# Moving additions, long exponentials, a reciprocal and mask-and-mix work to other quarters of a unit in a two-layer state-space block

## The chip, the cores and the metric

One core of a Trainium2 chip. The metric is the device time of one execution in microseconds (us), less is better.

## The reference, cut to what matters

Four sequences of 512 tokens, 512 features. A layer norm with a modulation per sequence, a Mamba2-style scan, a gated residual, a second layer norm and a linear layer with a binarized weight. The scan is the part that matters here:

```python
xBCzA = einsum('bld,ed->ble', h, in_proj_w)        # x, B, C, z and A for each token
xBC = silu(conv(xBC) + bias)                       # 4 taps, by channel
dt = softplus(A_log)                               # 64 heads
x_in = x / dt
y = ssd_chunk_scan(x_in * dt, -dt, B, C, CHUNK)    # exp(cumulative sums of -dt), within and between chunks
yf = y + D * x_in                                  # needs D / dt: the reciprocal
out = einsum('bld,ed->ble', yf * silu(z + z_bias), out_proj_w)
```

Within a chunk the scan computes, for each head, C·B products times exp(sum differences) below the diagonal, times x; between chunks it carries a state.

## The kernel before, in words

Three stages follow each other, and overlap at the seams: a first part (norms, modulation, transposed activations, dt and its sums), the main loop, and a tail (output projection, second norm, linear layer). Every float32 product with a weight is made of three products of high and low parts, so a low part is a subtraction on GpSimd or VectorE.

The main loop has 16 steps (four pairs of head groups, four sequences each). A step projects six tiles of 128 channels by 512 tokens (types t0 and t1: x; t2: B; t3: C; t4 and t5: the gate z) and is cut into 4 **units** of 128 tokens (two chunks of 64); so there are 64 units. Iteration `v` of the loop runs from -2 to 63, and each engine has its own written-out order for the four **quarters** `sl` = 0 to 3 of an iteration. Semaphores alone tie the engines together; each engine executes its list strictly in order. In iteration v:

- **TensorE** (`tensor`, L1214): in quarter 0 `diagonal(v)` (64 matmuls, L1292, which need the mixed decays of unit v), `offdiagonal(v)` (L1265), `states(v+1)` (L1278), `gram(v+1)` (L1305); then three half tiles of projection (L1234, six matmuls each) in quarters 1 to 3, `turn_x(v+2)` (L1245) in quarter 1 and `turn_b(v+2)` (L1254) in quarter 3. Pieces of the next weights (L1322) are transposed at some slots 4v and 4v+3 (`W_AT`, L972); then `turn_x` waits until ScalarE has copied the piece of quarter 0 (L1357), because both use one PSUM bank.
- **ScalarE** (`scalar`, L1378), in each quarter: copies of a weight piece (L1437, L1438), `linear` of a finished tile (L1386), `spread(v+2)` in quarter 2 (L1418), `copy_b(v+2)` in quarter 3 (L1423), `tanh` (L1393), and last the exponentials of unit u = v+2: three short ones per head (L1403) in quarter 0, the long one of 512 columns (L1410, `exponent`) in quarter 1, three short ones in quarter 2 and two in quarter 3. `exponent` waits for `taken`, which GpSimd's additions raise.
- **GpSimd** (`gpsimd`, L1628): `fade` (L1647), low parts of weight pieces (L1679), `weigh(v+2)` (L1637, after `spread`), `skip` in one iteration of four (L1658, after its broadcast load `load_skips`), `gate_out` (L1672) and `sum_up` (L1665) at a step's seam, and `less_sums(v+3)` (L1688): one addition of 512 columns on the sums of unit v+3, after their load `load_decays` has landed.
- **VectorE** (`vector`, L1489): in quarter 1 `update(v+1, 0)` (L1571, L1568) and `collect(v)` (L1553 to L1556); in quarter 2 `mask(v+1)` (L1530), `update(v+1, 1)` and the two `mix` of unit v+1 (L1538), which need both exponentials of that unit; in each quarter the `silu` (L1521) and after it the three taps (L1500) of the tiles that are due. By the tables of lags (L961 to L963) a step's taps fall into quarters 0 and 3 alone, and quarter 1 has one silu, that of the t1 tile, in a step's first unit; quarter 2 has none.
- **SyncE** (`sync`, L1083) issues all DMAs in one order: `load_decays(v+4)` after `diagonal(v)`, `load_scales`, `store`, `load_skips`, weights.

dt of sequences 2 and 3 (the second half, `pb` = 1) is finished while the loop is already running: its reciprocal and product (`skips`, L635, 512 columns each) run on VectorE at iteration 4, quarter 3, and `store_skips(1)` on SyncE at v = 5. In the first part GpSimd's order is low parts 8 to 11 (L423), `less_sums` 0 and 1, low parts 12 to 15, `chunk_starts(1)`, and the zeroing of `Xp` (L469), for which ScalarE waits before it enters the loop (L1447).

## Time and profile before

| | |
|---|---|
| median of 3 runs | 661.71 us (656.8 to 664.96) |
| the profiled execution | 666.12 us, its span 664.4 us |
| TensorE busy | 589.9 us (89%) |
| VectorE busy | 522.6 us (79%) |
| ScalarE busy | 467.3 us (70%) |
| GpSimd busy | 416.2 us (63%) |
| mean granted TensorE clock | 0.978 |

A busy share is an average over three stages. "Busy" of TensorE is the union of its matmuls' times. The profile's "L" numbers are lines of the kernel before. `sums` and `m_M` are the two buffers that hold the decays of even and odd pairs of units, `pair` is the PSUM pair of the scan, `bank` the banks of the projection.

### The profile page before, as it was taken

The page shows a single profiled execution, that of the slowest core. Times are in us where ns is not written, and L with a number is a line of the kernel's source. Part 1 is how long each engine was busy: PE and PEld are TensorE (multiplying, and loading weights), DVE is VectorE, ACT ScalarE, POOL GpSimd, SP SyncE. Part 2 cuts the span into 40 slices and gives each one's busy share as a digit, 9 for nine tenths or more (in the row PEclk, how much of TensorE's full clock was granted, in tenths as well). Part 3 has the DMA queues.
Part 4 walks back from the last instruction along what each step waited for, and adds up shares of the span by engine and source line. Part 5 has one row for each costly group of instructions (what it writes and reads, how often), then busy time and mean ns, then how long its engine had stood idle before and what let it go on. Part 6 is the DMA issues. An engine that isn't in the chain of part 4 may idle for free.

```text
span 664.4 us, 21396 instructions
## 1 busy us (share of the span) xinstructions
PE 589.9 (89%) x8225; PEld 461.7 (69%) x8225; DVE 522.6 (79%) x991; ACT 467.3 (70%) x1290; POOL 416.2 (63%) x474
## 2 busy tenths in 40 slices
PE   3789779879899999989999988999987899999995
PEld 2456567657677777767777766877865667888884
DVE  5798699858688897888888976798888476687766
ACT  1888668647779677878777884878988427656565
POOL 2774424538576674875856865677787656766652
PEclk9899799989999999999999997999999999999999
DMA  8747243663854654767365396866849814444411
GB/s 289 221 156 207 74 121 96 168 165 105 193 144 117 175 165 120 172 145 186 110 181 174 112 199 182 182 140 134 194 136 239 261 54 141 151 132 127 127 47 65
DMA packets 64413, 101.48 MB, mean 153 GB/s; under 512 B 12884, under 2 KB 30324, under 8 KB 63800
## 3 DMA queue, kind: packets, MB, share of 16 engines
q1 hardware_dynamic: 64312, 100.11, 55.4%
q8 instruction: 66, 1.08, 0.8%
q14 instruction: 35, 0.29, 0.2%
HBM read 85.91 MB, written 14.18 MB: 151 GB/s over the span
## 4 chain that ended last, share of the span: by engine, by line
PE 52%; DVE 13%; issue 9%; POOL 8%; ACT 7%; DMA 6%; SPq 5%; DVEq 0%; POOLq 0%; ACTq 0%
PE bank L1234 23%; PE bank L2029 12%; DVE m_cv L1500 5%; PE pair L1292 5%; PE bank L2060 4%; ACT m_cv L1386 2%; PE pair L1265 2%; PE bank L1322 2%; POOL h_lo L423 2%; POOL m_t L1672 2%; DMA p_wa_raw<-in_L_attn_in_proj_w_dram 1%; DMA m_dd<-dd_scratch 1%; PE bank L1245 1%; PE pair L1278 1%; DVE sums L1538 1%
## 5 line engine op out<-in xcount | busy, mean ns | idle before, releaser
L1234 PE MATMUL bank<-h_hi,w_hi 128*128 128x512 f32 x384 | 170.5, 444 | 2.1 <-issue 2.1
L1500 DVE SCALAR_TENSOR_TENSOR m_cv<-bank,gpc,m_cv 128x511 f32<-128x511 f32 (+2 forms) x192 | 143.3, 747 | 33.1 <-ACT m_cv L1386 28.5
L1234 PE MATMUL bank<-h_hi,w_lo 128*128 128x512 f32 x384 | 154.3, 402 | 0.0
L1234 PE MATMUL bank<-h_lo,w_hi 128*128 128x512 f32 x384 | 153.4, 399 | 0.1
L1647 POOL TENSOR_TENSOR m_S<-m_S,m_cd 128x128 f32<-128x128 f32 x96 | 40.1, 418 | 86.5 <-DVE m_S L1571 49.8
L1386 ACT ACTIVATE m_cv<-bank,gpc 128x512 f32<-128x512 f32 x96 | 71.6, 746 | 26.2 <-PE bank L1234 26.1
L1234 PEld LDWEIGHTS bank<-h_hi,w_hi 128*128 128x128 f32 x384 | 73.9, 193 | 21.6 <-issue 3.6
L1234 PEld LDWEIGHTS bank<-h_hi,w_lo 128*128 128x128 f32 x384 | 73.7, 192 | 17.4 <-issue 0.3
L1234 PEld LDWEIGHTS bank<-h_lo,w_hi 128*128 128x128 f32 x384 | 74.4, 194 | 9.3
L1403 ACT ACTIVATE sums<-sums,less 128x64 f32<-128x64 f32 x256 | 71.0, 342 | 5.0 <-POOL m_Xp L469 4.0
L1403 ACT ACTIVATE m_M<-m_M,less 128x64 f32<-128x64 f32 x256 | 70.6, 349 | 0.8 <-DMA m_M<-a_scratch 0.8
L1637 POOL TENSOR_TENSOR m_Xw<-m_Xp,wend 128x256 f32<-128x256 f32 x64 | 39.9, 624 | 45.0 <-ACT m_Xp L1418 44.9
L1883 POOL TENSOR_TENSOR t_y_lo<-h_lo_place,t_y_hi 128x1024 fp32r<-128x1024 f32 x16 | 38.9, 2434 | 41.0 <-ACT t_y_hi L1829 36.4
L1393 ACT ACTIVATE bank<-m_cv 128x512 f32<-128x512 f32 x96 | 58.0, 604 | 4.9 <-DVE m_cv L1500 4.6
L2029 PE MATMUL bank<-h_hi,t_y_hi 128*128 128x512 f32 x128 | 51.6, 403 | 2.3 <-POOL t_y_lo L1883 2.3
L2029 PE MATMUL bank<-h_lo,t_y_hi 128*128 128x512 f32 x128 | 50.8, 397 | 1.0 <-issue 1.0
L2029 PE MATMUL bank<-h_hi,t_y_lo 128*128 128x512 f32 x128 | 50.7, 396 | 0.0
L1688 POOL TENSOR_TENSOR sums<-sums,less 128x512 f32<-128x512 f32 x32 | 33.4, 1045 | 26.3 <-DMA sums<-a_scratch 26.3
L1658 POOL TENSOR_TENSOR m_t<-m_xs,m_dd 128x512 f32<-128x512 f32 x32 | 40.6, 1292 | 7.3 <-DMA m_dd<-dd_scratch 6.7
L1292 PE MATMUL pair<-sums,m_Xp 64*32 64x64 f32 x2048 | 28.3, 225 | 16.4 <-DVE sums L1538 10.9
L1538 DVE SCALAR_TENSOR_TENSOR m_M<-m_M,pair 128x512 f32<-128x512 f32 x64 | 41.1, 682 | 2.1 <-DVE pair L1530 0.5
L1538 DVE SCALAR_TENSOR_TENSOR sums<-sums,pair 128x512 f32<-128x512 f32 x64 | 41.1, 684 | 0.0
(180 smaller groups left out, 1392.5 us busy)
## 6 DMA issues: line engine op xcount, KB each, us to landing
sums<-a_scratch SPq DMA_DIRECT2D x64, 256.0 KB, 5.2
m_M<-a_scratch SPq DMA_DIRECT2D x64, 256.0 KB, 5.6
m_ea<-ea_scratch SPq DMA_DIRECT2D x32, 256.0 KB
m_dd<-dd_scratch SPq DMA_DIRECT2D x32, 256.0 KB
y_scratch<-m_t SPq DMA_DIRECT2D x16, 512.0 KB, 3.4
h_lo_place<-y_scratch SPq DMA_DIRECT2D x16, 512.0 KB, 4.5
p_wm<-in_L_wmod_dram SPq DMA_DIRECT2D x6, 1024.0 KB, 7.4
m_wraw<-in_L_attn_in_proj_w_dram SPq DMA_DIRECT2D x18, 256.0 KB, 6.2
```

The costliest lines, as they stand in the source:

```text
L1234: ins = pe.matmul(A[k % 4][:, :], w[:, t, kc, :], h[:, n % NB, kc, :], start=(m == 0), stop=(m == 11))
L1292: ins = pe.matmul(YS[32 * j:32 * j + 32, c, q * Q:(q + 1) * Q], Xp[half, u % 2, HG * q + h, :], decays_of(u)[half, q, h * Q:(h + 1) * Q], ...
L1386: act.activation(cv[:, k % 3, :], A[k % 4][:, :], ACT.Identity, scale=scale, bias=bias).then_inc(lin_done, 1)
L1393: act.activation(A[k % 4][:, :], cv[:, k % 3, :], ACT.Tanh).then_inc(tanh_done, 1)
L1403: ins = act.activation(own, own, ACT.Exp, bias=s.less[:, gp, b, i, h:h + 1])
L1500: ins = dve.scalar_tensor_tensor(out=cv[:, k % 3, lag:], in0=A[k % 4][:, 0:L - lag], scalar=s.gpc[:, gp, o:o + 1], in1=cv[:, k % 3, lag:], ...
L1538: dve.scalar_tensor_tensor(out=m, in0=m, scalar=1.0, in1=g, op0=ALU.min, op1=ALU.mult).then_inc(m_done, 1)
L1637: pool.tensor_tensor(Xw[:, :, :].rearrange("p q (j e d) -> p (q j) e d", e=2, d=HD), src, w, ALU.mult).then_inc(xw_done, 1)
L1647: pool.tensor_tensor(S1[:, c, :].rearrange("p (h d) -> p h d", h=HG), S[:, (m - 1) % 4, :].rearrange("p (h d) -> p h d", h=HG), cd[:, b // ...
L1658: pool.tensor_tensor(t1[:, q, :], xs[:, n % 2, q, :], dd[:, q, :], ALU.mult).then_inc(t1_done, 1)
L1883: pool.tensor_tensor(y_lo[:, st.b % 2, :, :], yt_v(st.b), y_hi[:, st.b % 2, :, :].bitcast(F32), ALU.subtract).then_inc(ylo_done, 1)
L2029: ins = pe.matmul(OB[i][:, :], y[:, i, k, :], w[k], start=(k == 0 and m == 0), stop=(k == KI - 1 and m == 2))
```

## The change

The additions `less_sums` and the long exponential `exponent` are done one unit later: GpSimd adds on unit v+2 instead of v+3, ScalarE takes the long exponential of unit v+1 in quarter 0 instead of that of unit v+2 in quarter 1; the short ones of unit v+2 move from quarters 0, 2, 3 to 1, 2, 3. VectorE's mask, update and mixes of unit v+1 move from quarter 2 to quarter 1, ahead of quarter 1's silu. The reciprocal and its product are cut into four of 128 columns: the first half's all at their old place, the second half's one per iteration at v = 2 to 5; its store moves from v = 5 to v = 6. In the first part only one `less_sums` is left, and all low parts go ahead of it; of the four first loads of decays, the third goes behind the stores of the decays, the fourth to v = -1.

```diff
@@ store_skips
-        sp.wait_ge(a_skip, 2 * pb + 2)
+        sp.wait_ge(a_skip, 8 * pb + 8)
@@ first part, gpsimd
-        for n in range(8, 12):
+        for n in range(8, 16):
             low_part(n)
         less_sums(pool, 0)
-        less_sums(pool, 1)
-        for n in range(12, 16):
-            low_part(n)
         chunk_starts(1)
@@ skips
-        dt = s.chain[:, pb, 0, :]
-        dve.reciprocal(dt, dt).then_inc(a_skip, 1)
-        dve.wait_ge(a_skip, 2 * pb + 1)
-        dve.tensor_scalar(dt, dt, dcol[:, 0:1], None, ALU.mult).then_inc(a_skip, 1)
+        for k in these:
+            dt = s.chain[:, pb, 0, k * P:(k + 1) * P]
+            dve.reciprocal(dt, dt).then_inc(a_skip, 1)
+            dve.wait_ge(a_skip, 8 * pb + 2 * k + 1)
+            dve.tensor_scalar(dt, dt, dcol[:, 0:1], None, ALU.mult).then_inc(a_skip, 1)
@@ main part, sync
-            for u in range(4):
-                load_decays(u)
+            load_decays(0)
+            load_decays(1)
             start.store_decays(sp, 0)
             load_chunk_decays(0)
+            load_decays(2)
...
+                if v == -1:
+                    load_decays(3)
...
-                if v == 5:
+                if v == 6:
                     start.store_skips(sp, 1)
@@ main part, scalar
-                    if u < NU:
-                        if sl == 1:
-                            exponent(u)
-                        else:
-                            exponent_of_heads(u, *((0, 3), None, (3, 6), (6, 8))[sl])
+                    if sl == 0 and 0 <= v + 1 < NU:
+                        exponent(v + 1)
+                    if sl > 0 and u < NU:
+                        exponent_of_heads(u, *((0, 3), (3, 6), (6, 8))[sl - 1])
@@ main part, vector
-                        start.skips(dve, 0)
+                        start.skips(dve, 0, range(4))
...
-                    if sl == 2 and 0 <= v + 1 < NU:
+                    if sl == 1 and 0 <= v + 1 < NU:
                         mask(v + 1)
                         update(v + 1, 1)
                         mix(v + 1, 0)
...
-                    if (v, sl) == (4, 3):
-                        start.skips(dve, 1)
+                    if 2 <= v < 6 and sl == 3:
+                        start.skips(dve, 1, range(v - 2, v - 1))
@@ main part, gpsimd
-                if 2 <= v + 3 < NU:
-                    less_sums(pool, v + 3)
+                if 1 <= v + 2 < NU:
+                    less_sums(pool, v + 2)
```

## Rows read from the trace of the kernel before

**Rows 1.** Busy time in a stretch: us, then PE, PEld, DVE, ACT, POOL (x instructions), PEclk, DMA.
```profile
152.00:500.00 348.00, 326.54 (x5891) 258.37 (x5890) 289.63 (x583) 272.35 (x816) 241.84 (x304) 0.99 0.61 157
```
**Rows 2.** Waits from 140 to 500 us: us in total, times, longest us.
```profile
PE pair L1292 <- DVE sums L1538: 6.7, 11, 0.8
PE pair L1292 <- DVE m_M L1538: 3.1, 6, 1.0
...
ACT m_M L1410 <- POOL m_M L1688: 17.7, 12, 3.2
ACT sums L1410 <- POOL sums L1688: 15.7, 9, 8.3
```
**Rows 3.** TensorE in order of time: start us, us, instruction, [idle before <- what ended it].
```profile
216.23 0.85 PE L1292 MATMUL pair<-sums,m_Xp 64*32 64x64 f32 x64 [0.81 <-DVE sums L1538]
...
229.21 0.85 PE L1292 MATMUL pair<-m_M,m_Xp 64*32 64x64 f32 x64 [0.50 <-DVE m_M L1538]
```
**Rows 4.** VectorE in order of time, iterations 16 to 18.
```profile
213.69 0.68 DVE L1521 SCALAR_TENSOR_TENSOR m_xs<-bank,m_cv 128x512 f32<-128x512 f32 x1
...
214.69 1.28 DVE L1538 SCALAR_TENSOR_TENSOR sums<-sums,pair 128x512 f32<-128x512 f32 x2
...
222.87 0.69 DVE L1521 SCALAR_TENSOR_TENSOR m_gate<-bank,m_cv 128x512 f32<-128x512 f32 x1 [0.70 <-ACT bank L1393]
224.04 2.31 DVE L1500 SCALAR_TENSOR_TENSOR m_cv<-bank,gpc,m_cv 128x511 f32<-128x511 f32 x3 [0.48 <-ACT m_cv L1386]
...
227.66 1.28 DVE L1538 SCALAR_TENSOR_TENSOR m_M<-m_M,pair 128x512 f32<-128x512 f32 x2
```
**Rows 5.** GpSimd in order of time, iterations 16 and 17.
```profile
218.38 1.05 POOL L1688 TENSOR_TENSOR m_M<-m_M,less 128x512 f32<-128x512 f32 x1
...
224.68 1.04 POOL L1688 TENSOR_TENSOR sums<-sums,less 128x512 f32<-128x512 f32 x1
```
**Rows 6.** ScalarE in order of time, iterations 17 and 18.
```profile
219.47 0.64 ACT L1410 ACTIVATE m_M<-m_M 128x512 f32<-128x512 f32 x1 [3.17 <-POOL m_M L1688]
220.01 0.67 ACT L1386 ACTIVATE m_cv<-bank,gpc 128x512 f32<-128x512 f32 x1
...
221.36 0.82 ACT L1403 ACTIVATE m_M<-m_M,less 128x64 f32<-128x64 f32 x3
222.08 0.27 ACT L1423 ACTIVATE m_BTs<-bank 128x128 f32<-128x128 f32 x1
...
223.23 0.78 ACT L1386 ACTIVATE m_cv<-bank,gpc 128x512 f32<-128x512 f32 x1
```
**Rows 7.** ScalarE, then TensorE, in order of time, iteration 25 (with a weight piece).
```profile
271.12 0.38 ACT L1437 ACTIVATE w_hi<-bank 128x256 fp32r<-128x256 f32 x1 [1.17 <-PE bank L1322]
...
272.37 0.63 ACT L1410 ACTIVATE m_M<-m_M 128x512 f32<-128x512 f32 x1 [0.59 <-POOL m_M L1688]
...
272.32 0.38 PE L1245 MATMUL bank<-ident,m_xs 128*128 128x128 f32 x2
```
**Rows 8.** GpSimd, ScalarE, TensorE in order of time, where the loop begins.
```profile
62.14 1.04 POOL L1688 TENSOR_TENSOR sums<-sums,less 128x512 f32<-128x512 f32 x1 [7.34 <-DMA sums<-a_scratch]
...
72.44 0.82 ACT L1403 ACTIVATE sums<-sums,less 128x64 f32<-128x64 f32 x3 [4.02 <-POOL m_Xp L469]
...
77.99 0.70 PE L1278 MATMUL pair<-m_Xw,m_BTs 64*64 64x128 f32 x8 [3.25 <-ACT p_grow L755]
```
**Rows 9.** The reciprocals, in the groups of instructions: count, busy us, mean ns.
```profile
L638 DVE RECIPROCAL chain<-chain 128x512 f32<-128x512 f32 x2 | 6.7, 3342 | 0.0
```
**Rows 10.** The chain that ended last (start us, us), then GpSimd in order of time.
```profile
129.62 9.73 DMA m_dd<-dd_scratch
...
139.48 2.52 POOL L1658 TENSOR_TENSOR m_t<-m_xs,m_dd 128x512 f32<-128x512 f32 x2 [6.68 <-DMA m_dd<-dd_scratch]
```
**Rows 11.** GpSimd, then TensorE, in order of time, at the loop's end.
```profile
517.73 1.04 POOL L1688 TENSOR_TENSOR m_M<-m_M,less 128x512 f32<-128x512 f32 x1 [2.18 <-DMA m_M<-a_scratch]
...
521.14 0.50 PE L2029 MATMUL bank<-h_hi,t_y_hi 128*128 128x512 f32 x1 [0.92 <-POOL t_y_lo L1883]
```

More of the change, by code:

```diff
@@ L633, in less_copy_second, with skips @@
             act.activation(dst, src, ACT.Copy, scale=-1.0).then_inc(le_ev, 1)
-    def skips(dve, pb):
-        dt = s.chain[:, pb, 0, :]
-        dve.reciprocal(dt, dt).then_inc(a_skip, 1)
-        dve.wait_ge(a_skip, 2 * pb + 1)
-        dve.tensor_scalar(dt, dt, dcol[:, 0:1], None, ALU.mult).then_inc(a_skip, 1)
+    def skips(dve, pb, these):
+        for k in these:
[3 more added lines that the diff above has]
+            dve.tensor_scalar(dt, dt, dcol[:, 0:1], None, ALU.mult).then_inc(a_skip, 1)
     def decays(act, pb):
```

## The prediction

> **What bounds the kernel now.** I read the busy times by stretch first. In the loop's steady part (152 to 500 us) TensorE is busy 326.5 of 348 us [rows 1]: 21.5 us of idle time is all that this stretch can give back. The view of waits then tells what this idle time is. TensorE waits for the mixes before `diagonal` 17 times, 9.8 us in all from 140 to 500 us, while ScalarE stands 33.4 us in 21 waits before its long exponential, for GpSimd's additions [rows 2]. ScalarE is not the fullest engine, so the question is whether that wait lies on a ring that closes over TensorE. The order of time of iterations 16 to 19 says it does. GpSimd's addition ends at 219.43 (218.38 + 1.05) [rows 5]; ScalarE, idle for 3.17 us, starts the long exponential at 219.47 and the linear of quarter 2 at 220.01, and from there to the linear of the next iteration at 223.23 it has no gap [rows 6]; VectorE waits for it twice (0.70 and 0.48), takes taps, collects, and mixes from 227.66 to 228.94; TensorE waits 0.50 for that mix [rows 3, 4]. The projection tile that TensorE finishes next feeds ScalarE, VectorE's taps and update, GpSimd's fade, and so the addition of the next step. No member of this ring has slack, so what is put into it lengthens the step.
>
> **The change part by part.** All sums are made against the profiled execution, 666.1 us (span 664.4 and 1.7 around it); it is 4.4 us above the median 661.7, and I carry the difference over to the median.
>
> *Mask and mixes in quarter 2.* There are no taps in quarters 1 and 2 of a steady iteration, so all that the mixes overtake is one silu per step, the one at 213.69, in the first unit of each step. Its successor starts 0.6 us later. In that unit TensorE's wait (0.81 at 216.23) is for the mix [rows 3, 4], so `diagonal` can start 0.6 us earlier there: ten such waits in the steady part, at most 6 us, if the earlier TensorE is of use. The silu of t1 ends some 1.7 us later; its readers are `turn_x` of the next step and a projection four tiles on, over 5 us away, so it costs nothing.
>
> *Long exponential in quarter 0.* GpSimd's addition stands at the same place of its list; ScalarE now needs it one quarter earlier, with the three short exponentials behind it instead of ahead. In iteration 17 ScalarE has those three done before it starts its 3.17 us of waiting, so they are free today. After the change the long one still starts at 219.47 (GpSimd gates it), and the three short ones come between it and the linear: 0.72 us (221.36 to 222.08) [rows 6]. This is inside the ring: the linear goes from 223.23 to 223.95, VectorE's taps by the same amount, `diagonal` from 229.21 to 229.93. The 0.6 us won at 216.23 is lost again, since TensorE only waits longer at the end of the same ring. Where the linear of quarter 2 waited for TensorE by 0.4 to 2.0 us (iterations 13, 21, 29, 37, 45), the 0.72 is absorbed and the step stays as it is. Iterations 17, 33 and 49 pay 0.72 each: 2.2 us.
>
> *The same with a weight piece.* In iterations 9, 25, 41, 53 and 57 a piece is copied at the start of quarter 1. In 25 ScalarE copies it at 271.12, ahead of its wait, and TensorE's `turn_x` passes at 272.32 [rows 7]. After the change the copy stands behind the long exponential, which cannot start before 272.37: copy from 272.9, done at 273.5, `turn_x` 1.2 us late; the linear is late by 0.72 + 0.54. In the next iteration (26) the wait for the addition repeats (GpSimd's skip is ahead of it, as at 224.68 [rows 5]) and `turn_x` loses some 0.7 more. Together 1.9 us, five times: 9.5 us. The bounds of this term are 0 (TensorE's idle time elsewhere in the step absorbs it) and 13 (2.6 each, all waits in full); I take 9.5 because the step's other waits are short.
>
> *Additions one unit later.* They no longer wait for their load. Those waits lie on GpSimd where it has time; the additions that gate ScalarE in a step's second unit had no such wait (none in [rows 5]), so I cost this at 0 in the steady part. At the loop's end the addition waits 2.18 us for a load and holds the low part for which TensorE waits 0.92 [rows 11]; it is now that of an earlier unit. I take -1.5, between -0.9 and -2.2.
>
> *Start of the loop.* GpSimd waits 7.34 us for the first decays, with the last four low parts and the zeroing behind it, and ScalarE waits 4.02 for that, until 72.44 [rows 8]. After the change the low parts fill that wait, `Xp` is zero at about 68.7 and ScalarE starts 3.7 us earlier. TensorE's `states(0)` at 77.99 has waited 3.25; it now waits only for dt, about 2.6 earlier. VectorE, the fullest engine from here to 110 us, starts its first taps about 4 us earlier, so `diagonal(3)` comes some 3.9 earlier.
>
> *Reciprocal in quarters.* 3.34 us of 512 columns [rows 9] make four of at least 0.84; the lump that stands before the taps at 128.5 is gone and with it a wait of TensorE of 2.9 us, but 1.1 us comes into each of iterations 2 to 5. No 128-column reciprocal is in the trace. Bounds for all the extra instructions of both halves: 0 and 2 us (six more pairs, 0.3 each by the short VectorE rows); I take 0.5, for the first half, and hide the rest. The Trainium skill (VectorE: DVE Perf Modes, the section on the TRN2 errata) speaks against this part: a fixed extra latency for each instruction with an SBUF source, 58 cycles in its table and about 150 by its own check, so that tiles of 512 and more are advised. By that, an estimate, twelve more instructions are 0.7 to 1.9 us, inside the bounds; the trace has no row that tells.
>
> *The load behind it.* The broadcast of the first half's reciprocals lands 9.73 us after its issue and holds GpSimd's skip for 6.68 us; its addition, and ScalarE, come after [rows 10], the 8.3 us wait [rows 2]. SyncE's order up to that load is unchanged and is gated by `diagonal(3)`, so it lands 3.9 us earlier, at 135.5; that TensorE would be there 6 us earlier does not help. Then long exponential, mix and `diagonal(7)` follow in a row, with `states(8)` at 143.1 against 146.0. The start keeps -2.9 of its -3.9; bounds 0 and -6.3. `store_skips(1)` at v = 6 waits with nothing urgent behind it.
>
> **Sum:** 2.2 + 9.5 - 2.9 - 1.5 + 0.5 = +7.8 us, 673.9 us for the profiled execution, 669.5 on the basis of the median.
>
> **The rivals.**
> *A, the ring gives way (faster).* GpSimd, freed of load waits and with VectorE's update 0.6 earlier, brings the gating addition at least 0.72 us sooner. Then the short exponentials stay hidden, the five copies are in time, and the ten waits of the first unit are won: -6 - 2.9 - 1.5 = -10.4, 651 us. For: the waits at the mixes are real [rows 2]. Against: between 213.2 and 219.4 GpSimd has no gap, and what starts it is an update after taps that don't move. It decides if ScalarE's long exponential in iteration 17 starts 0.7 us or more before the relative place it has now.
> *B, the third unit too (slower by more).* In iterations like 18 ScalarE waits for the addition at 224.68 in quarter 0 as well, with spread, tanh and the gate's silu behind it, 0.6 us beyond the shift I counted. If VectorE cannot hide it, 12 steps pay 0.6: +7, 676.5 us. For: VectorE waits for ScalarE's tanh at such places. Against: that lateness is met by TensorE's own 6.2 us to the next `diagonal`.
> *C, the seam wins more.* With less traffic ahead of it the broadcast lands in some 5 us, not 9.73: another -3.4, 666 us.
>
> **How the numbers follow.** Forecast 0.48 (its own range 664 to 675), A 0.27, B 0.15, C 0.10. A measurement of this kernel tells about 2% (13 us) from no change: below 648.5 is faster, above 675 slower. Faster needs all of A and more: 0.06. Slower is B with its upper half and the forecast's upper end: 0.17. Within: 0.77. The range takes in A's upper part and B: 653 to 680. Predicted: 669.5 us.
>
> **What would show it.** Right: ScalarE's wait for L1688 grows from 33 to 50 us and more; after it come three L1403 and only then L1386; `turn_x` (L1245) shows waits on ScalarE's copies in iterations 9, 25, 41, 53, 57; the waits of `diagonal` move from the step's first unit to its third, over 1 us each; ScalarE enters the loop near 68.8 us; L638 has 8 executions near 0.9 us. Wrong: the loop's steady part gets shorter than before between `diagonal(8)` and `diagonal(60)` (355.3 us), or `diagonal(8)` doesn't come earlier than 153 us.

## The result, and the profile after

| | before | after |
|---|---|---|
| median | 664.96 us (15 runs, 656.8 to 667.68) | 668.91 us (15 runs, 667.24 to 673.99) |
| ratio to before | | 1.0097, 95% interval 1.0066 to 1.0128 |
| the profiled execution, its span | 666.12 us, 664.4 us | 667.24 us, 665.4 us |

The change makes the kernel about 1% slower, some 6.4 us by the ratio (0.0097 of 665). The two medians of the table lie 3.95 us apart; the ratio, here and below, is taken from fast runs alone, with the slow ones of a kernel left out. Either way it is under the 2% within which this case calls a time the same, though the interval does not reach down to 1. The forecast was 669.5 us, or +7.8 on the median it was made against; that median (3 runs) is 661.71, the one of 15 runs 664.96. The two profiled executions differ by 1.1 us only, so they show where time went but not the whole of it: each of the two has stalls that no wait explains, below.

In what follows L numbers are those of the kernel after, unless another is named: `diagonal` is L1293 there, the projection L1235, `turn_x` L1246, the long exponential L1411, the short ones L1404, the linear L1387, the piece copies L1438 and L1439. GpSimd's and VectorE's loop lines kept theirs.

The busy time of the steady stretch of the kernel after, the same columns as [rows 1]:

```profile
152.00:500.00 348.00, 326.52 (x5892) 256.50 (x5891) 290.48 (x584) 269.87 (x813) 244.23 (x307) 1.00 0.59 157
```

TensorE is busy 326.52 us, where it was 326.54: the same. What has changed is what its 21.5 idle microseconds are made of. The view of waits from 140 to 500 us, kernel after (us in total, times, longest us):

```profile
ACT m_M L1411 <- POOL m_M L1688: 65.5, 26, 12.2
...
PE pair L1293 <- DVE m_M L1538: 12.0, 5, 8.4
...
POOL m_t L1658 <- DMA m_dd<-dd_scratch: 9.9, 1, 9.9
```

ScalarE's waits for GpSimd's addition have doubled, from 33.4 us in 21 to 65.5 in 26 [rows 2]. One `diagonal` waits 8.4 us, and GpSimd's skip 9.9 us for its load. The next fence is TensorE's own waits in the steady stretch alone (152 to 500 us), kernel after; its first line is a wait that TensorE did not have, that of `turn_x` for the copy of a weight piece:

```profile
PE bank L1246 <- ACT m_wst L1439: 9.5, 9, 1.7
PE pair L1293 <- DVE m_M L1538: 3.6, 4, 1.4
PE bank L1235 <- issue: 2.7, 2, 1.8
PE pair L1293 <- issue: 1.8, 3, 1.4
```

and the same view and stretch of the kernel before:

```profile
PE pair L1292 <- issue: 5.8, 3, 3.7
...
PE bank L1234 <- issue: 2.1, 2, 1.2
PE bank L1322 <- issue: 1.7, 1, 1.7
```

The waits for the mixes fell from 9.8 [rows 2] to 4.3 us (3.6, and 0.7 for `sums`), those for the copies of weight pieces rose from 0.5 in all to 9.5 at `turn_x` and 1.5 elsewhere. "Issue" is time in which TensorE waited for nothing that the profile shows: 9.6 us in the execution of before, 4.5 in that of after. These stalls are up to 3.7 us each, and here they hide 5 us of the difference, and some 2.5 more by the lower clock behind the longest of them. What causes them is open; the last section says where they fall.

Now iteration 17, where the prediction had its ring. ScalarE in order of time, kernel after, which answers to [rows 6]:

```profile
218.57 0.63 ACT L1411 ACTIVATE m_M<-m_M 128x512 f32<-128x512 f32 x1 [3.85 <-POOL m_M L1688]
219.11 0.81 ACT L1404 ACTIVATE m_M<-m_M,less 128x64 f32<-128x64 f32 x3
219.83 0.67 ACT L1387 ACTIVATE m_cv<-bank,gpc 128x512 f32<-128x512 f32 x1
```

and TensorE in order of time in the same kernel, which answers to [rows 3]:

```profile
214.72 0.85 PE L1293 MATMUL pair<-sums,m_Xp 64*32 64x64 f32 x64 [0.23 <-DVE sums L1538]
...
229.02 0.85 PE L1293 MATMUL pair<-m_M,m_Xp 64*32 64x64 f32 x64 [1.45 <-DVE m_M L1538]
```

The short exponentials stand between the long one and the linear: from the start of the one to that of the other it is 1.26 us (218.57 to 219.83), where it was 0.54 (219.47 to 220.01 in [rows 6]), 0.72 more. `diagonal(17)` waits 0.23 us, not 0.81: 0.6 won. `diagonal(19)` waits 1.45, not 0.50. From the one to the other (start to start) it was 12.98 us and is 14.30: the 0.6 given back, and 0.72 on top.

Iteration 25, with a weight piece: ScalarE in order of time, kernel after, which answers to [rows 7]:

```profile
272.11 0.63 ACT L1411 ACTIVATE m_M<-m_M 128x512 f32<-128x512 f32 x1 [3.15 <-POOL m_M L1688]
272.65 0.37 ACT L1438 ACTIVATE w_hi<-bank 128x256 fp32r<-128x256 f32 x1
272.91 0.38 ACT L1439 ACTIVATE m_wst<-bank 128x256 f32<-128x256 f32 x1
273.18 0.82 ACT L1404 ACTIVATE m_M<-m_M,less 128x64 f32<-128x64 f32 x3
```

and TensorE in order of time, iterations 25 and 26 of that kernel:

```profile
273.34 0.44 PE L1246 MATMUL bank<-ident,m_xs 128*128 128x128 f32 x2 [1.45 <-ACT m_wst L1439]
...
280.68 0.44 PE L1246 MATMUL bank<-ident,m_xs 128*128 128x128 f32 x2 [0.51 <-ACT m_wst L1439]
```

The copy stands behind the wait for the addition; `turn_x` waits for the copy, 1.45 us and then 0.51.

The start. The first row is ScalarE's entry to the loop, kernel after, in order of time (it answers to [rows 8]); the last two are TensorE at `diagonal(7)` and `diagonal(8)`:

```profile
70.38 0.83 ACT L1404 ACTIVATE sums<-sums,less 128x64 f32<-128x64 f32 x3 [0.33 <-POOL m_Xp L466]
...
145.27 1.17 PE L1293 MATMUL pair<-m_M,m_Xp 64*32 64x64 f32 x64 [8.45 <-DVE m_M L1538]
...
153.57 0.86 PE L1293 MATMUL pair<-sums,m_Xp 64*32 64x64 f32 x64
```

ScalarE enters at 70.4 instead of 72.44, with 0.33 us of waiting, not 4.02. But `diagonal(8)` starts at 153.57, and was at 153.03: by then nothing of the start's gain is left in this execution. The chain that ended last, kernel after, from 124 to 146 us, says what took it (start us, us, what; [rows 10] has the same load of the kernel before):

```profile
123.16 1.25 POOL m_t L1672
...
124.43 0.39 SPq L1135
...
128.27 11.16 DMA m_dd<-dd_scratch
...
140.78 1.26 POOL m_t L1658
142.04 1.01 POOL m_M L1688
...
143.07 0.64 ACT m_M L1411
```

GpSimd's `gate_out` releases SyncE's store of the output (L1135); the load of the reciprocals comes after it in SyncE's order, is on its way from 128.27 on for 11.16 us, and skip, addition, long exponential, mix and `diagonal(7)` follow one after another. Part of those 11.16 us may be the change's own doing. While the load is on its way SyncE issues the next decays, which it did not do before. SyncE in order of time, the kernel before and then the kernel after:

```profile
141.18 1.08 SPq L1098 DMA_DIRECT2D m_M<-a_scratch  x2
...
131.44 1.08 SPq L1096 DMA_DIRECT2D m_M<-a_scratch  x2
```

In the kernel before, `store_skips(1)` stands ahead of these two loads (256 KB each) and SyncE waits until the store has landed, at about 141.2; with the store at v = 6 they go out at 131.44, while the reciprocals are in flight from 128.27 to 139.43. The runs below sort by this: the load took 9.73, 9.69 and 10.22 us in the kernels with the store at v = 5 (before, e5, e6), and 11.16, 12.05, 11.50, 11.71 and 11.13 in those with it at v = 6 (after, e1, e2, e3, e7). No run moves the store alone, so that the added traffic is the cause is argued and not shown.

### The profile page after: what moved, and what is told of

It reads as the page before. It is cut to its first block, busy times and chain, and to the rows that moved or that the text cites. A ratio compares the mean times of both kernels' runs of the same rounds, so it can differ in the third digit from the quotient of the medians.

```text
span 665.4 us, 21408 instructions
## 1 busy us (share of the span) xinstructions
PE 590.9 (89%) x8225; PEld 461.4 (69%) x8225; DVE 524.2 (79%) x1003; ACT 465.5 (70%) x1290; POOL 417.4 (63%) x474
## 4 chain that ended last, share of the span: by engine, by line
PE 48%; POOL 14%; DVE 14%; issue 10%; ACT 8%; DMA 4%; SPq 1%; DVEq 1%; POOLq 0%; ACTq 0%
PE bank L1235 20%; PE bank L2029 11%; DVE m_cv L1500 5%; PE pair L1293 4%; PE bank L2060 4%; POOL m_t L1672 3%; POOL m_t L1658 2%; POOL m_M L1688 2%; ACT m_cv L1387 2%; PE pair L1266 2%; DMA m_dd<-dd_scratch 2%; POOL m_S L1647 2%; DMA p_wa_raw<-in_L_attn_in_proj_w_dram 2%; PE bank L1323 1%; PE bank L1246 1%
## 5 line engine op out<-in xcount | busy, mean ns | idle before, releaser
L1235 PE MATMUL bank<-h_hi,w_hi 128*128 128x512 f32 x384 | 170.0, 443 | 0.9 <-issue 0.9
L1235 PE MATMUL bank<-h_hi,w_lo 128*128 128x512 f32 x384 | 153.6, 400 | 1.8 <-issue 1.8
L1235 PE MATMUL bank<-h_lo,w_hi 128*128 128x512 f32 x384 | 152.5, 397 | 0.0
L1235 PEld LDWEIGHTS bank<-h_hi,w_hi 128*128 128x128 f32 x384 | 73.4, 191 | 19.7 <-issue 2.1
L1235 PEld LDWEIGHTS bank<-h_hi,w_lo 128*128 128x128 f32 x384 | 73.2, 191 | 19.3 <-issue 2.3
L1387 ACT ACTIVATE m_cv<-bank,gpc 128x512 f32<-128x512 f32 x96 | 71.6, 745 | 16.1 <-PE bank L1235 15.8
L1235 PEld LDWEIGHTS bank<-h_lo,w_hi 128*128 128x128 f32 x384 | 74.1, 193 | 9.2
L1404 ACT ACTIVATE sums<-sums,less 128x64 f32<-128x64 f32 x256 | 71.0, 341 | 0.3 <-POOL m_Xp L466 0.3
L1404 ACT ACTIVATE m_M<-m_M,less 128x64 f32<-128x64 f32 x256 | 71.1, 343 | 0.0
L1411 ACT ACTIVATE m_M<-m_M 128x512 f32<-128x512 f32 x32 | 20.2, 631 | 70.9 <-POOL m_M L1688 70.9
L1521 DVE SCALAR_TENSOR_TENSOR m_gate<-bank,m_cv 128x512 f32<-128x512 f32 x32 | 22.1, 690 | 24.7 <-ACT bank L1394 24.7
```

Source lines behind the costliest of these rows:

```text
L1235: ins = pe.matmul(A[k % 4][:, :], w[:, t, kc, :], h[:, n % NB, kc, :], start=(m == 0), stop=(m == 11))
L1387: act.activation(cv[:, k % 3, :], A[k % 4][:, :], ACT.Identity, scale=scale, bias=bias).then_inc(lin_done, 1)
L1404: ins = act.activation(own, own, ACT.Exp, bias=s.less[:, gp, b, i, h:h + 1])
```

## The experiments

My theory after the result: two things cost, and both only while ScalarE waits for an addition of GpSimd. The short exponentials stand behind that wait, and so do the copies of the weight pieces. The rivals were VectorE's order (mixes ahead of the silu), the quartered reciprocal, and the start. Ratios are to the kernel before, with their 95% intervals. e1 to e4 are made from the kernel after, e9, e11 and e12 from e4, the others from the kernel before.

**e1: ScalarE's order back, the additions left late.**

```diff
-                    if sl == 0 and 0 <= v + 1 < NU:
+                    if sl == 1 and 0 <= v + 1 < NU:
                         exponent(v + 1)
-                    if sl > 0 and u < NU:
-                        exponent_of_heads(u, *((0, 3), (3, 6), (6, 8))[sl - 1])
+                    if sl != 1 and u < NU:
+                        exponent_of_heads(u, *((0, 3), None, (3, 6), (6, 8))[sl])
```

> The changed kernel, but ScalarE's order of quarters 0 and 1 as before (three short exponentials in quarter 0, the long one of unit v+1 in quarter 1); additions, mixes and reciprocals stay changed. Theory 1 (the ring: the three short exponentials and the copies of weight pieces stand behind the gated long exponential): TensorE's waits at turn_x (L1246 <- ACT m_wst, 9 times, 9.5 us) go, the 1.45 us waits at diagonals 19 and 35 shrink to 0.7 or less, 10 us less than the changed kernel: ratio to the kernel before 0.991 to 0.998. Rival (the long exponential, now later in the list, makes VectorE's mixes late everywhere): the waits at turn_x go but waits for mixes grow by as much in other units, ratio 1.005 to 1.015.

Measured: 659.52 us, ratio 0.9948 (0.9903 to 0.9992). The difference to the kernel after is 0.0149, some 9.9 us; with both intervals (0.0031 and 0.0044, added as squares) plus or minus 3.6. The prediction had 2.2 + 9.5 = 11.7 for this. The waits of `turn_x` on piece copies in TensorE's list are gone. Of its waits from 152 to 500 us, kernel e1:

```profile
PE pair L1293 <- issue: 5.9, 3, 3.5
PE pair L1293 <- DVE m_M L1538: 4.5, 8, 0.9
...
PE bank L1246 <- ACT h_hi L1433: 1.1, 1, 1.1
```

So the order on ScalarE is the whole of the loss, and the rest of the change gains about half a per cent (its interval ends just below 1).

**e2: the long exponential behind the copy, but still ahead of the short ones.**

```diff
-                    if sl == 0 and 0 <= v + 1 < NU:
+                    if sl == 1 and 0 <= v + 1 < NU:
                         exponent(v + 1)
```

> The changed kernel with the long exponential of unit v+1 at the place of quarter 1, still ahead of the three short ones: only the copy of a weight piece (and one tanh per step) overtakes it. It separates the two terms of the ring. Theory 1: turn_x's waits go (the five iterations with a piece cost 0.7 instead of 1.9 each, 6 us less), the three iterations without a piece still pay 0.7: ratio to before 0.999 to 1.004. Rival (order of the short exponentials is what matters): no change against the changed kernel, 1.007 to 1.012.

Measured: 664.35 us, ratio 1.0019 (0.9972 to 1.0067). It lies between the kernel after and e1: 0.0078 (5.2 us, plus or minus 3.8) below the one, 0.0071 (4.7 us, plus or minus 4.3) above the other. The two halves of the loss, copy and short exponentials, are not told apart in size by these intervals. TensorE in order of time in e2, at `diagonal(17)` and `diagonal(19)`:

```profile
212.22 0.85 PE L1293 MATMUL pair<-sums,m_Xp 64*32 64x64 f32 x64 [0.23 <-DVE sums L1538]
226.52 0.85 PE L1293 MATMUL pair<-m_M,m_Xp 64*32 64x64 f32 x64 [1.47 <-DVE m_M L1538]
```

14.30 us from the one to the other, as in the kernel after: the ring has kept its 0.72. Of the copies' share `turn_x` no longer waits, but the transposes of the weight pieces (L1323) wait for the copy 3.1 us in 5 times from 152 to 500 us, where the kernel after had 1.5 in one.

**e3: the mask and the mixes back in quarter 2, all else as after.**

```diff
-                    if sl == 1 and 0 <= v + 1 < NU:
+                    if sl == 2 and 0 <= v + 1 < NU:
                         mask(v + 1)
```

> The changed kernel with mask, update and mixes back in quarter 2 (VectorE alone as before). My prediction said that the 0.6 us won in each step's first unit is lost again at the end of the ring: by it the time stays within 2 us of the changed kernel, ratio to before 1.008 to 1.014, with waits of 0.4 to 0.8 at diagonals 17, 21, 25 and smaller ones at 19. Rival (each of the 16 steps really gains 0.6 us by the earlier mixes): 8 to 10 us slower than the changed kernel, ratio 1.020 or more.

Measured: 670.03 us, ratio 1.006 (1.0013 to 1.0107), no different from the kernel after (0.0037 apart, plus or minus 0.0056), and a little under the range expected. TensorE in order of time, at the same two places of e3:

```profile
216.87 0.85 PE L1293 MATMUL pair<-sums,m_Xp 64*32 64x64 f32 x64 [0.81 <-DVE sums L1538]
...
230.56 0.85 PE L1293 MATMUL pair<-m_M,m_Xp 64*32 64x64 f32 x64 [1.21 <-DVE m_M L1538]
```

The wait of the first unit is back at 0.81, that of the third falls from 1.45 to 1.21, and the step is as long as it was: from `diagonal(16)` to `diagonal(20)` 27.05 us in e3 and 27.08 in the kernel after. What is won at the first unit is given back by the end of the ring. The rival, that the early mixes are worth 8 to 10 us, has fallen.

**e4: the additions at the head of GpSimd's iteration.** If ScalarE's wait for the addition is what makes order cost, the other cure is to take the wait away. In the kernel after no addition of the steady part waits for its load, since it stands one unit later; so it might stand first.

```diff
                 done, m = v // UPS - 1, v % UPS
+                if 1 <= v + 2 < NU:
+                    less_sums(pool, v + 2)
...
-                if 1 <= v + 2 < NU:
-                    less_sums(pool, v + 2)
                 if v >= 0 and i == UPS - 1 and n < LAST:
```

> The changed kernel with GpSimd's addition less_sums(v+2) at the head of its iteration, ahead of fade, splits, gate_out, weigh and skip. Theory 1: the addition is what closes the ring; its load has landed two units earlier, so it runs in GpSimd's idle time, ScalarE's 53 us of waits for L1688 nearly vanish, also the 8.4 us wait at diagonal 7, and what is left is TensorE's own work: 15 to 20 us less than the changed kernel, ratio to before 0.980 to 0.990. Rival (GpSimd is the bound: what is put ahead delays fade and weigh by 1 us, and with them the states): the gain is 5 us or less, ratio 1.000 or above, with new waits of VectorE's update for L1647 or of states for L1637.

Measured: 657.89 us, ratio 0.9871 (0.9795 to 0.9948), 15 us (plus or minus 5.5) below the kernel after by the ratios, with ScalarE's order left as the change put it. Of the 13.1 us by which the two profiled spans differ, 5.0 are won before `diagonal(8)` (148.61 for 153.57) and 7.9 from there to `diagonal(60)` (348.2 us for 356.1, in spite of 8.1 us of "issue" stalls there for 4.5): the ring is the larger part of the gain, the seam the rest. GpSimd's addition and ScalarE's long exponential of iteration 16 to 17, kernel e4, in order of time (GpSimd first):

```profile
201.33 1.06 POOL L1688 TENSOR_TENSOR m_M<-m_M,less 128x512 f32<-128x512 f32 x1
...
207.69 0.64 ACT L1411 ACTIVATE m_M<-m_M 128x512 f32<-128x512 f32 x1
...
211.29 0.69 ACT L1387 ACTIVATE m_cv<-bank,gpc 128x512 f32<-128x512 f32 x1 [2.25 <-PE bank L1235]
```

The addition is 5 us ahead of its reader, the long exponential waits for nothing, and the linear waits for TensorE: the ring is open. What is left of TensorE's waits from 152 to 500 us is mostly "issue" (9.8 of 16.1 us).

**e5: of the start, only the four low parts ahead of the additions** (the kernel before, and this).

```diff
-        for n in range(8, 12):
+        for n in range(8, 16):
             low_part(n)
         less_sums(pool, 0)
         less_sums(pool, 1)
-        for n in range(12, 16):
-            low_part(n)
```

> The kernel before, with one part of the change alone: in the first part, low parts 12 to 15 go ahead of the two additions. Theory 1 (my step on the start): ScalarE enters the loop near 70 us instead of 72.4, states(0) follows 1 to 2 us earlier, VectorE's first taps 2.5 earlier; of it 1 to 2 us are left behind the broadcast load of iteration 5: ratio 0.996 to 1.000, and diagonals 1 to 5 come 2 to 3 us earlier in the trace. Rival (the start is gated by dt and its chain alone): diagonals 1 to 5 move by less than 1 us.

Measured: 663.21 us, ratio 0.9977 (0.9914 to 1.004): as expected, and not told from no change. In its trace the start does keep its gain. `diagonal(3)` comes 2.4 us earlier than in the kernel before (108.23 for 110.59) and `diagonal(8)` 5.0 earlier (148.00 for 153.03). Here the reciprocal is whole and its store at v = 5, and the load of the first half's reciprocals stands in the chain that ended last, kernel e5, as:

```profile
126.23 9.69 DMA m_dd<-dd_scratch
```

It lands at 135.9, 3.4 us earlier than in the kernel before, which is near where the prediction had put it for the kernel after (135.5). The 5.0 are more than the start won, so one profile gives such a place to some 2 us only.

**e6: only the mask and the mixes in quarter 1** (the kernel before, and this; the edit is that of e3 the other way).

> The kernel before, with mask, update and mixes in quarter 1 and nothing else. Theory 1 (the ring decides): waits of diagonals 17, 21, 25, 33 fall from 0.4 - 0.8 to 0.2 or less, but those in steps that the ring closes (diagonals 19, 35) grow by 0.6, and the steps 16 to 20 and 32 to 36 last as long as before; the time changes by -3 to 0 us, ratio 0.995 to 1.000. Rival (each step gains its 0.6 us): -8 us or more, ratio 0.988 or less.

Measured: 663.31 us, ratio 1.0017 (0.9965 to 1.0068). A little outside what I expected and on the other side of 1; the interval holds both. The waits of `diagonal(19)` and `diagonal(35)` grew, but by 0.3 each (to 0.82 and 1.17) and not by 0.6. The move alone gains nothing.

**e7: only the quartered reciprocals and their later store** (the kernel before, and this).

```diff
-    def skips(dve, pb):
+    def skips(dve, pb, these):
...
-                        start.skips(dve, 0)
+                        start.skips(dve, 0, range(4))
...
-                    if (v, sl) == (4, 3):
-                        start.skips(dve, 1)
+                    if 2 <= v < 6 and sl == 3:
+                        start.skips(dve, 1, range(v - 2, v - 1))
```

> The kernel before, with the reciprocal in quarters and its store at v = 6, and nothing else. Theory 1 (my step): the wait of 2.9 us before diagonal 6 shrinks to about 1, but the broadcast load of iteration 5 gates what follows, so diagonal 8 moves by less than 1.5 us: ratio 0.998 to 1.002. 128-column reciprocals of 0.85 to 0.95 us. Rival (the lump is on the path): diagonal 8 comes 2 to 3 us earlier, 0.995 to 0.997; or the smaller instructions cost: slower by 2 us.

Measured: 668.34 us, ratio 1.0107 (1.0004 to 1.021): slower than I expected, with an interval that begins just above 1; the medians (668.34 for 665.21) make it half as much. TensorE in order of time, `diagonal(6)`, `states(8)` and `diagonal(8)`, kernel e7:

```profile
132.52 0.85 PE L1293 MATMUL pair<-m_M,m_Xp 64*32 64x64 f32 x64 [0.69 <-DVE m_M L1539]
...
148.17 0.70 PE L1279 MATMUL pair<-m_Xw,m_BTs 64*64 64x128 f32 x8 [7.21 <-ACT m_BTs L1424]
156.34 0.86 PE L1293 MATMUL pair<-sums,m_Xp 64*32 64x64 f32 x64
```

The 2.9 us wait for the mix behind the long reciprocal is down to 0.69, as predicted, and `states(8)` waits 7.21 us instead: the load of the reciprocals holds the same chain, so what is won ahead of it is waited for behind it. But the load itself comes later. In the chain that ended last, kernel e7:

```profile
130.38 11.13 DMA m_dd<-dd_scratch
```

It lands at 141.5, 2.2 us later than in the kernel before, with the decays of `m_M` issued at 133.40 while it is in flight; `diagonal(8)` is 3.3 us late. From `diagonal(12)` on e7 is within 0.7 us of the kernel before, but that execution of the kernel before has 2.9 us of "issue" stalls between `diagonal(8)` and `diagonal(12)` and e7 has none there, so the two profiles agree at the end only because of a stall. Some 3 us lost at the seam is what e7's profile shows. e11 asks the question a second time.

**e8: the additions at the head, but of unit v+3** (the kernel before, and this). It asks whether "one unit later" is needed for e4.

```diff
+                if 2 <= v + 3 < NU:
+                    less_sums(pool, v + 3)
                 if v >= 4 and m == 0:
                     sum_up(done, 1)
...
-                if 2 <= v + 3 < NU:
-                    less_sums(pool, v + 3)
```

> The kernel before, with its addition on unit v+3 moved to the head of GpSimd's iteration: the mend of the ring without the change. It asks whether the addition one unit later is needed for it. Theory 1 (the ring is opened by the early addition, but the load of unit v+3 is issued only after diagonal(v-1) and lands some 5 us later): ScalarE's waits for L1688 shrink, GpSimd waits for the load in most units by 1 to 3 us, with fade and weigh behind it; a part of the gain, ratio 0.985 to 0.998. Rival (the load's landing gates GpSimd more than the ring did): 1.000 or above.

Measured: 681.01 us, ratio 1.0312 (1.0184 to 1.044). My theory fell and the rival stood. GpSimd's waits from 152 to 500 us in e8:

```profile
POOL sums L1688 <- DMA sums<-a_scratch: 49.5, 12, 7.0
...
POOL m_M L1688 <- DMA m_M<-a_scratch: 26.3, 17, 3.6
```

29 of its additions wait for their loads, 75.8 us, with all of GpSimd's list behind them; in e4 it is 8 additions and 18.0 us. So the part of the change that I costed at 0 in the steady part, the additions one unit later, is what lets them stand at the head at little cost.

**e9: e4, with the load of the second sequence's reciprocals one iteration earlier.** In e4 one large wait was left at the start: skip waited 9.31 us for this load.

```diff
                 if v == 3:
+                    load_skips(1)
                     start.store_sums(sp, 1)
...
-                if v == 4 or (v > 2 and i == 2 and n < LAST):
-                    load_skips(v // UPS + (v != 4))
+                if v > 2 and i == 2 and n < LAST:
+                    load_skips(v // UPS + 1)
```

> The kernel with the additions at the head of GpSimd's iteration (e4), and in it the load of the reciprocals of the second chunk (L1108, load_skips(1)) issued in SyncE's iteration 3, ahead of the stores of that iteration, and not in iteration 4. In e4 this load lands at 136.4 us and GpSimd's skip waits 9.3 us for it, with weigh and fade of states(8) behind it; TensorE waits 4.1 us there. Theory (the rest of the start's gain is held by this load alone): it is issued some 7 to 9 us earlier, the skip waits under 2 us, TensorE's 4.1 us go, ratio to the kernel before 0.978 to 0.985. Rival (something else holds states(8), as VectorE's silu of x or ScalarE's copy for it): the same ratio as e4, 0.986 to 0.990, with a wait of like size at another tile.

Measured: 653.46 us, ratio 0.9795 (0.9722 to 0.9869). GpSimd's skip in order of time, then TensorE's `diagonal(7)` and `diagonal(8)`, kernel e9:

```profile
131.30 2.54 POOL L1659 TENSOR_TENSOR m_t<-m_xs,m_dd 128x512 f32<-128x512 f32 x2 [3.74 <-DVE m_gate L1522]
...
135.67 0.85 PE L1294 MATMUL pair<-m_M,m_Xp 64*32 64x64 f32 x64 [0.90 <-DVE m_M L1539]
...
142.10 0.86 PE L1294 MATMUL pair<-sums,m_Xp 64*32 64x64 f32 x64
```

The skip no longer waits for a load, TensorE's 4.1 us at `states(8)` are gone, and `diagonal(8)` starts 6.5 us earlier than in e4 (148.61). SyncE issues the load at 109.0, which is 15 us earlier than in e4 (124.1), not the 7 to 9 I had expected: in iteration 3 it stands ahead of that iteration's stores, too. By time alone e9 isn't told from e4 (their ratios differ by 0.0076, plus or minus 0.011), and its ratio rests on three runs, one of them 644.73; e10 tests the load by itself.

**e10: that load alone, in the kernel before.** The edit is that of e9.

> The kernel before, with that load alone moved from SyncE's iteration 4 to 3. Theory: the wait of 8.3 us ahead of the second step's last diagonal is the load's; it goes, and 4 to 7 us of it reach the end, since TensorE needs that much less idle time there: ratio 0.990 to 0.995. Rival (the additions of GpSimd, late at this place because of their own loads, hold it too): under 2 us, ratio 0.997 to 1.001.

Measured: 659.99 us, ratio 0.9943 (0.9907 to 0.9979), 3.8 us. The gain is clear of noise, a little under the 4 to 7 us that I expected. `diagonal(8)` in order of time, kernel e10:

```profile
147.34 0.86 PE L1293 MATMUL pair<-sums,m_Xp 64*32 64x64 f32 x64
```

In the kernel before it starts at 153.03; `diagonal(7)` starts at 140.90 in e10 and at 141.31 in the kernel before. The 5.7 us are won between the two.

**e11: e4, with each reciprocal in one piece of 512 columns, at its place in the kernel before** (e7's edit undone in e4).

> The kernel with the additions at the head (e4), with both reciprocals in one piece of 512 columns again, at the places that they had in the kernel before. If the quarters cost time (e7 measured 1.011 with an interval that touches no change): 3 to 7 us faster than e4, ratio to the kernel before 0.977 to 0.983. If they cost nothing but only moved the wait of TensorE near 128 us: the same as e4 or up to 3 us slower, ratio 0.986 to 0.992, with a wait of TensorE of 2 to 3 us back near 125 us.

Measured: 655.42 us, ratio 0.986 (0.9811 to 0.9908); e4's is 0.9871. The second of the two readings: in the times the quarters cost nothing that shows (0.0011 apart, plus or minus 0.009, which is 6 us), and without them the wait is back:

```profile
129.27 0.85 PE L1292 MATMUL pair<-m_M,m_Xp 64*32 64x64 f32 x64 [3.52 <-DVE m_M L1537]
```

(TensorE in order of time, kernel e11, `diagonal(6)`.) Its profile sides with e7's: with the store back at v = 5 SyncE issues the decays of `m_M` only at 136.16, behind the landing, and `diagonal(8)` starts at 144.01, 4.6 us earlier than in e4, in spite of that wait. So both profiles put a cost of 3 to 5 us on the quarters with their later store, at this one place, while of the two times one (e7) shows a cost and the other (e11) none. Which it is in the median execution stays open, and so does which of the two parts, the cut or the later store, bears it.

**e12: e9, with ScalarE's order as in e1.**

> As e9_add_head_dd_early, and ScalarE has three short exponentials in quarter 0 and the long one in quarter 1, as in the kernel before. Theory (the order of the exponentials matters only while the long one waits for GpSimd; with the additions at the head that wait is gone): the same time as e9_add_head_dd_early within 0.4%. Rival (the order itself costs, since the short ones stand between the long one and the linear): 3 to 5 us faster than it.

Measured: 650.93 us, ratio 0.9812 (0.9755 to 0.9869). Its ratio is 0.0017 above that of e9, its median 2.5 us below; the runs don't tell the two apart (plus or minus 0.009). The order that is worth 9.9 us in the kernel after (e1) is worth no more than these runs can tell once the additions are early. e9 and e12 both beat the kernel before, by some 2%, and the kernel after by 3%.

## Why the prediction was right, and where it was not

- **The ring.** Predicted: 0.72 in iterations 17, 33 and 49, and the 0.6 of the first unit won and given back. Shown: 12.98 us became 14.30 between `diagonal(17)` and `diagonal(19)`, which is both. Step by step, by the starts of the first `diagonal`s of the steps, the steps of 17, 33 and 49 grew by 0.74, 0.38 and 1.20 us. The first two are the ring's. The 1.20 is not shown to be: the step of 49 has an "issue" stall of 1.83 us in the kernel after that the kernel before has not, and in e4 and e9, where the ring is open, the same step has the like stall (1.68, 1.66) and grew by as much (1.03, 1.05). In e3, which has ScalarE's new order and no stall there, that step is 27.45 us, 0.42 longer than in the kernel before and 0.7 longer than in e5, e7 and e10 (26.70 to 26.74). So the ring shows 1.1 us in two steps, of 1.4 predicted, and in the third the stall hides what it costs. The steps of 12, 20 and 36, with neither a ring payment nor a piece, changed by 0.13 or less; those of 28 and 44 shrank by 1.95 and 4.56, by stalls of the kernel before: one of 1.87 us in the first, and in the second one of 3.70 (1.67 in all in the kernel after), behind which its granted clock is 0.52 from 400 to 405 us and 0.79 to 410.
- **The weight pieces.** Predicted 1.9 us five times. The steps of 25, 41, 53 and 57 grew by 1.52, 1.32, 1.70 and 2.05; that of 9 by 1.6 once two "issue" stalls of the kernel before are taken out (2.9 us). That is 8.2 for 9.5. e1 measured the two terms together at 9.9 plus or minus 3.6 for 11.7. The mechanism of both is shown and their sum is right within e1's error; e2 parts them only roughly (5.2 and 4.7 us, each plus or minus 4).
- **The first-unit move** was costed at nothing net: e3 and e6 agree, within some 3 to 4 us each.
- **What would show it.** ScalarE's waits reached 65.5 us (50 and more predicted); three L1404 follow the long one; `turn_x` waits at the named iterations; the first unit's wait fell to 0.23 and that of the third rose to 1.45 (in iterations 19 and 35; elsewhere it is smaller than the "over 1 us each" that I wrote). From `diagonal(8)` to `diagonal(60)` it is 356.1 us, against 355.3. It would have been near 361 but for the 5 us less of "issue" stalls, and near 364 with the clock behind them, which the prediction did not know of; a mark less than 1 us from being missed says little.
- **The step that failed: the start's -2.9.** "`diagonal(8)` doesn't come earlier than 153 us" was a mark of being wrong, and it came at 153.57. The ramp itself was right: `diagonal(3)` starts 1.5 us earlier (109.09 for 110.59), in an execution that enters the loop 1.1 to 2.6 us later than those of e1 to e4 (70.38 for 67.81 to 69.30); in e1, with the same start, it is 3.6 earlier. The failed sentence is "SyncE's order up to that load is unchanged and is gated by `diagonal(3)`, so it lands 3.9 us earlier, at 135.5". It landed at 139.4, where it had landed before. The order up to the load was unchanged, but its gate was not `diagonal(3)`: the chain shows GpSimd's `gate_out` and the store behind it. The load was issued only 1.0 us earlier (126.77 for 127.73), and was on its way for 11.16 us instead of 9.73. The prediction put the later store at nothing ("waits with nothing urgent behind it"); but moved to v = 6 it no longer holds back the loads of `m_M`, which now share the time of flight (that they lengthen it is argued, above). What I said came behind it (long exponential, mix, `diagonal(7)`, `states(8)` in a row) came so, 3.9 us late. The other traces show how much was lost. In e1, e2 and e3, with the same start, the load lands at 137.7 to 137.9 and `diagonal(8)` comes at 151.4 to 151.9, 1.1 to 1.7 us earlier than before: they keep about half of the -2.9, and the profiled execution of the kernel after keeps none. In e5, with the store at v = 5, it lands at 135.9 and 5.0 us are kept. That this load holds the seam is what e9 and e10 show, by issuing it earlier.
- **The quarters' +0.5.** The sum of VectorE's busy time grew by 1.6 us (522.6 to 524.2), within the 0 to 2. Their cost, if there is one, is not in this busy time but in the load of the point above: the profiles of e7 and e11 show 3 to 5 us at `diagonal(8)`, the times of e7 and e11 disagree.
- **The loop's end, -1.5.** The addition that waited 2.18 us for its load [rows 11] waits no more, nor does TensorE behind it; but from `diagonal(60)` to `diagonal(63)` the two profiles differ by 0.3 us only. From `diagonal(63)` to the end both have 132.6. Of the -1.5 the profiles show 0.3; the term isn't tested by a run of its own.
- **The rivals.** A (the ring gives way) fell: ScalarE's long exponential came 3.24 us behind `diagonal(17)` before and comes 3.85 behind it after. B's seven microseconds are nowhere: none of the plain steps grew. C asked for a landing in some 5 us; it took 11.16.

Why the sum came so near: +9.9 for the loop's two terms by e1 (9.3 by the steps, without that of 49), where 11.7 was predicted, and e1 says that the rest of the change is worth -3.5 us (0.9948, plus or minus 2.9), where the prediction had -3.9. This last agreement is partly luck, since neither the start's part of it nor that of the loop's end is found where I put it. The forecast of +7.8 and the measured +6.4 also stand on other medians of the kernel before (661.71 and 664.96), and that 669.5 fell so near 668.91 owes as much to this.

## What to carry to other kernels

Before an instruction that waits is moved forward on its engine, list what stands between its old place and its new one: all of that is now behind the wait, and here it cost its own length (0.72 us) in iteration 17, where the wait closes a ring over TensorE. If the order costs, look at the producer first: with the addition at the head of its own list, ScalarE's order made no difference that the runs could tell (e9 and e12, within 6 us), and it could stand there only because its load had been given one more unit to land (e8). When a ramp is made faster, follow the DMA at its end back to what really gates its issue in this trace, and list what else will be in flight with it when an order of issues changes: here the wait that was moved out of the way had also been holding other loads back.

## What the runs showed of the hardware that I had not expected

- **A long wait was paid twice.** TensorE's granted clock in the kernel after, in stretches of 5 us around the 8.45 us wait of `diagonal(7)` (the columns of [rows 1], TensorE alone):

```profile
140.00:145.00 5.00, 0.00 (x0) 0.50 0.22 76
145.00:150.00 5.00, 4.73 (x102) 0.52 0.50 176
150.00:155.00 5.00, 5.00 (x108) 1.00 0.04 13
```

After 8.45 us without a matmul the granted clock is at half, the lower of its two levels, and stays there for some 4.5 us of work: the 64 matmuls of `diagonal` take 1.17 us and not 0.85. The work from there through gram and the first half tile took 4.87 us (145.27 to 150.14), and the same work 3.29 at full clock (214.72 to 218.01): 1.6 us more, which no list of waits shows. In e9, where that wait is 0.90, the granted clock is 1.00 in every stretch from 125 to 155 us. Shorter waits did it too: behind the 3.52 us of e11's `diagonal(6)` (at 129.27) the clock is 0.66 from 130 to 135 us, and behind the 3.70 us stall of `diagonal(44)` in the kernel before it is 0.52 from 400 to 405.

- **A fixed part in each reciprocal.** The groups of instructions by line, VectorE, kernel after:

```profile
L636 DVE RECIPROCAL chain<-chain 128x128 f32<-128x128 f32 x8 | 7.6, 944 | 0.0
```

944 ns for 128 columns and 3342 for 512 [rows 9] give, if the time is linear in the columns (two points can't show that), 6.2 ns a column and 145 ns for each instruction. The Trainium skill (VectorE: DVE Perf Modes, the section on the TRN2 errata) gives a fixed 58 cycles in its table and about 150 by its own check; this case's rows are near the second, about 139 cycles if its 0.96 GHz is taken.

- **Stalls that have no releaser come back at the same matmul.** They were 9.6 and 4.5 us of TensorE's time from 152 to 500 us in the two profiles above, and they are not scattered. In 13 of the 14 traces (all but e8's) TensorE stops in `diagonal(44)` with 22 of its 64 matmuls left: for 3.70 us in the kernel before, 1.36 in the one after, 3.48 in e1, 1.74 in e2, 2.20 in e3, 2.61 in e4, 3.42 in e9. In ten it stops in `diagonal(28)` with 56 left, for 1.03 to 2.41 us; the kernel after, e3, e4 and e8 have no stall there. Each kernel was profiled once, so how much of this differs between executions of one kernel isn't known, and the cause is open. It follows that such stalls must be taken out of both kernels before a step is compared. Two profiles alone would have made this change 1.1 us slow; 15 runs of each made it 6.4 by the ratio.
